# Next block's norm in two-chunk steps between the accumulator adds, ScalarE snapshots of shared products, last store in quarters

### What is the reference?

```python
x = L0_attn_x                                   # [32, 2048, 1024] f32
x = x + attn(layernorm(x))                      # chunked linear attention, gate, W_o, residual inside
h = layernorm(x) @ ternary(W1).T + b1           # 1024 -> 4096
x = x + gelu(h) @ ternary(W2).T + b2            # 4096 -> 1024, exact gelu
```

### What was edited?

`fchunks` becomes single steps: `fold_a` of two chunks each (twice), `fold_b`, `fold_c`; `fcenter` and `fnorm` work on two chunks instead of four. In the `f2` stages these steps are spread between the accumulator adds. At p = 1 ScalarE copies the shared products from PSUM to the SBUF tiles `t11`, `t22`, `t12` (`snap`); TensorE then waits for the copy (`s_ks`), and `part` adds the copy. The second statistics product goes behind the last `f2(3)` of the half. The last output chunk of the last block leaves in four stores. Semaphore counts (`s_op` 12 a block, `s_fcen` 8) follow.

```diff
@@ gpsimd
+                    if b == nblk - 1 and m == 3:
+                        for k, (s_e, d, t) in enumerate(((s_e11, m, 0), (s_e12, 4 + m, 0), (s_e22, 4 + m, 1),
+                                                         (s_e21, m, 1))):
+                            e.wait_ge(s_e, q + 1)
+                            e.dma_start(bass.AP(out_t, d * 128 * T + b * BLK + t * SUB, [[T, 128], [1, SUB]]),
+                                        acc[:, d, t * SUB:(t + 1) * SUB]).then_inc(s_outq[k], 16)
+                        continue
@@ tensor
-                        e.wait_ge((s_ka, s_kd)[p][key], 4 * (q // 8) + m + 1)
+                        e.wait_ge((s_ka, s_ks)[p][key], 4 * (q // 8) + m + 1)
...
+                        f2(3, q + m)
                         if p == 0 and b + 1 < nblk and m == 3:
                             fstats(b + 1, 1)
-                        f2(3, q + m)
@@ scalar
+            def snap(q, key):
+                m = q % 4
+                g = 8 * (q // 4) + 8
+                src, dst, s_done, s_gelu = {"1": (ga[q % 2], t11, s_q[1], s_g11), "5": (gc, t22, s_q[5], s_g22),
+                                            "U": (ga[q % 2], t12, s_q[6], s_g12)}[key]
+                e.wait_ge(s_done, q + 1)
+                e.wait_ge(s_gelu, g)
+                if m >= 1:
+                    e.wait_ge(s_kd[key], 4 * (q // 8) + m)
+                e.copy(dst[:], src[:]).then_inc(s_ks[key], 1)
...
                     if p == 0:
                         keep(q, "1")
+                    else:
+                        snap(q, "1")
                     gelu(g, "22")
                     gelu(g, "21")
...
-                    elif b + 1 < nblk:
-                        rows_rstd(b + 1)
+                    else:
+                        if b + 1 < nblk:
+                            rows_rstd(b + 1)
+                        snap(q, "5")
+                        snap(q, "U")
+                        for m in (1, 2, 3):
+                            snap(q + m, "1")
+                            snap(q + m, "5")
+                            snap(q + m, "U")
@@ vector: steps
-                e.tensor_tensor(ff4[:], lo, hi, ALU.add).then_inc(s_ff4, 1)
+                e.tensor_tensor(ff4[:, 2 * c:2 * c + 2, :], lo, hi, ALU.add).then_inc(s_ff4, 1)
...
-                e.tensor_tensor(acc_t(m, which), src[:], acc_t(m, which), ALU.add).then_inc(s_kd[key], 1)
+                snap, which, s_e = {"1": (t11, "11", s_e11), "5": (t22, "22", s_e22), "U": (t12, "12", s_e12)}[key]
+                e.wait_ge(s_ks[key], 4 * (q // 8) + m + 1)
+                e.wait_ge(s_e, q - 3)
+                e.tensor_tensor(acc_t(m, which), snap[:], acc_t(m, which), ALU.add).then_inc(s_kd[key], 1)
```

VectorE's order in the `f2` stages (steps for the next block stand in `if nxt:`, left out here):

```diff
@@ p == 0
                         resid(q, "1")
+                        fold_a(b + 1, 0, 0, 0)
                         fin(q, "11")
+                        fold_a(b + 1, 0, 0, 1)
                         resid(q, "5")
+                        fold_b(b + 1, 0, 0)
                         resid(q, "U")
-                        fchunks(b + 1, 0, 0)
+                        fold_c(b + 1, 0, 0)
                         fin(q, "12")
                         fin(q, "22")
+                        fold_a(b + 1, 0, 1, 0)
                         resid(q + 1, "1")
                         fin(q + 1, "11")
+                        fold_a(b + 1, 0, 1, 1)
                         fin(q, "21")
-                        fchunks(b + 1, 0, 1)
+                        fold_b(b + 1, 0, 1)
                         resid(q + 1, "5")
+                        fold_c(b + 1, 0, 1)
                         resid(q + 1, "U")
                         fin(q + 1, "12")
...
@@ p == 1
                         fin(q, "11")
+                        fcenter(b + 1, 0, 0)
                         part(q, "5")
+                        fcenter(b + 1, 0, 1)
                         part(q, "U")
-                        fcenter(b + 1, 0, 0)
                         fnorm(b + 1, 0, 0)
+                        fnorm(b + 1, 0, 1)
                         part(q + 1, "1")
                         fin(q, "12")
                         fin(q, "22")
-                        fcenter(b + 1, 0, 1)
+                        fcenter(b + 1, 1, 0)
                         fin(q + 1, "11")
+                        fcenter(b + 1, 1, 1)
                         fin(q, "21")
-                        fnorm(b + 1, 0, 1)
+                        fnorm(b + 1, 1, 0)
                         part(q + 1, "5")
+                        fnorm(b + 1, 1, 1)
                         part(q + 1, "U")
                         fin(q + 1, "12")
...
                         part(q + 3, "U")
+                        sums(b + 1, 1)
                         fin(q + 3, "12")
+                        sums(b + 1, 2)
+                        sums(b + 1, 4)
```

More of the change, by code:

```diff
@@ L144, in build_core_program @@
         s_out = [sem(f"s_out{m}") for m in range(4)]
+        s_outq = [sem(f"s_outq{k}") for k in range(4)]
         s_f = {p: sem(f"s_fp{p}") for p in range(1, 8)}
@@ L159, in build_core_program @@
         s_ka = {k: sem(f"s_ka{k}") for k in ("1", "5", "U")}
+        s_ks = {k: sem(f"s_ks{k}") for k in ("1", "5", "U")}
         s_kd = {k: sem(f"s_kd{k}") for k in ("1", "5", "U")}
@@ L351, in load_x @@
             def load_x(j):
-                e.wait_ge(s_fcen, 4 * j)
+                e.wait_ge(s_fcen, 8 * j)
                 e.dma_start(xb[:], bass.AP(xmid, j * BLK, [[T, 128], [128 * T, DC], [1, BLK]])).then_inc(s_fx, 16)
@@ L377, in gpsimd @@
                                 bass.AP(acc, m * BLK, [[DC * BLK, 128], [4 * BLK, 2], [1, BLK]])).then_inc(s_out[m], 16)
-            for m in range(4):
+            for m in range(3):
                 e.wait_ge(s_out[m], 16 * nblk)
+            e.wait_ge(s_out[3], 16 * (nblk - 1))
+            for k in range(4):
+                e.wait_ge(s_outq[k], 16)
         def tensor(e):
@@ L550, in f1 @@
                 if n == 0:
-                    e.wait_ge(s_op, 8 * b + {1: 1, 2: 2, 7: 4, 4: 5, 5: 6, 6: 7, 3: 8}[P])
+                    e.wait_ge(s_op, 12 * b + {1: 2, 2: 4, 7: 7, 4: 9, 5: 10, 6: 11, 3: 12}[P])
                 bank = fb if P == 2 else fc if P in (5, 3) else fa[g % 2]
@@ L680, in means @@
                 if j >= 1:
-                    e.wait_ge(s_fcen, 4 * (j - 1) + 2 * t + 2)
+                    e.wait_ge(s_fcen, 8 * (j - 1) + 4 * t + 4)
                 if n == 0:
@@ L830, in scalar @@
                         g = b * NQ + p * 8 + n
+                        if n == 0 and p == 0 and b >= 1:
+                            e.wait_ge(s_kd["1"], 4 * b)
+                            e.wait_ge(s_kd["5"], 4 * b)
+                            e.wait_ge(s_kd["U"], 4 * b)
                         e.wait_ge(s_f[1], g + 1)
@@ L915, in norm1 @@
                 e.tensor_tensor(xns[j % 2][:], xc[:], rows(rows_r, DC), ALU.mult).then_inc(s_xn, 1)
-            def fchunks(j, t, k):
[L918 to L934, removed]
-                e.tensor_tensor(ff4[:], lo, hi, ALU.add).then_inc(s_ff4, 1)
[L936 to L939, removed]
@@ new lines, in fold_a @@
+            def fold_a(j, t, k, c):
+                n = 2 * (2 * j + t) + k
+                if c == 0:
+                    if k == 0:
+                        if j == 0:
+                            e.wait_ge(s_fx0[t], 16)
+                            e.wait_ge(s_fold, 2 * (nsub - t))
+                        else:
+                            e.wait_ge(s_fx, 16 * j)
+                        if j >= 1 and t == 0:
+                            e.wait_ge(s_op, 12 * j)
+                        if 2 * j + t >= 1:
+                            e.wait_ge(s_fst, 2 * (2 * j + t))
+                    else:
+                        e.wait_ge(s_fsq, 2 * (2 * j + t) + 2)
+                    if n >= 1:
+                        e.wait_ge(s_ffold, n)
+                if k == 0:
+                    lo, hi = (xb[:, d:d + 2, t * SUB:(t + 1) * SUB] for d in (2 * c, 4 + 2 * c))
+                else:
+                    lo, hi = (fsq[:, d:d + 2, :] for d in (2 * c, 4 + 2 * c))
+                e.tensor_tensor(ff4[:, 2 * c:2 * c + 2, :], lo, hi, ALU.add).then_inc(s_ff4, 1)
@@ new lines, in fold_b, with fold_c @@
+            def fold_b(j, t, k):
+                n = 2 * (2 * j + t) + k
+                e.wait_ge(s_ff4, 3 * n + 2)
+                e.tensor_tensor(ff4[:, 0:2, :], ff4[:, 0:2, :], ff4[:, 2:4, :], ALU.add).then_inc(s_ff4, 1)
+            def fold_c(j, t, k):
+                n = 2 * (2 * j + t) + k
+                e.wait_ge(s_ff4, 3 * n + 3)
+                e.tensor_tensor(ffold[k][:], ff4[:, 0, :], ff4[:, 1, :], ALU.add).then_inc(s_ffold, 1)
+            def fchunks(j, t, k):
+                fold_a(j, t, k, 0)
+                fold_a(j, t, k, 1)
+                fold_b(j, t, k)
+                fold_c(j, t, k)
@@ L946, in fvar, with fcenter @@
                 e.tensor_tensor(rstd[t][:], bs[:], msq[:], ALU.subtract).then_inc(s_fvar, 1)
```

(122 more changed lines are left out.)

### What did one profiled run look like?

How to read it: one execution, slowest core, us unless ns; L and a number is a source line. 1 busy time by engine, 2 the same in 40 slices (tenths; PEclk the granted TensorE clock), 3 DMA queues, 4 the chain that set the end, 5 groups by cost and what they waited for, 6 DMA issues and landing times.

```text
span 2669.9 us, 40979 instructions; the slowest of 8 cores (2665.6 to 2669.9 us)
## 1 busy us (share of the span) xinstructions
PE 2578.2 (97%) x12486; PEld 1165.1 (44%) x12486; DVE 1658.6 (62%) x2188; ACT 1203.6 (45%) x1715; POOL 80.1 (3%) x120
## 2 busy tenths in 40 slices
PE   5999999999999999999999999999999999999998
PEld 2444444444444444444444444444444444444443
DVE  2554546777777784656656657657657657657544
ACT  2356554444555534453453452552552542642541
POOL 1000000000000000000000000000000000000000
PEclk8999999999999999999999999999999999999999
DMA  9566554555665413225225225224324323423322
GB/s 177 136 184 184 157 158 132 138 140 160 163 169 154 98 56 106 79 70 193 80 75 188 77 84 174 91 77 156 108 79 141 115 91 135 123 84 120 113 85 91
DMA packets 108369, 329.95 MB, mean 124 GB/s; under 512 B 8578, under 2 KB 25218, under 8 KB 99970
## 3 DMA queue, kind: packets, MB, share of 16 engines
q1 hardware_dynamic: 80706, 235.06, 29.1%
q0 software_dynamic: 27456, 92.28, 12.9%
HBM read 272.78 MB, written 65.01 MB: 127 GB/s over the span
## 4 chain that ended last, share of the span: by engine, by line
PE 85%; DVE 8%; issue 3%; ACT 2%; DMA 1%; DVEq 0%; POOL 0%; ACTq 0%; POOLq 0%
PE pb L585 19%; PE pv L554 12%; PE stsq L554 9%; PE pb L512 8%; PE psm L554 8%; PE pb L449 8%; PE pb L484 8%; PE pb L460 8%; DVE ff L935 3%; DVE ff L937 1%; DMA prep<-wk_n 1%; DVE acc L1178 1%; PE pv L499 1%; PE pv L471 1%; PE pb L415 1%
## 5 line engine op out<-in xcount | busy, mean ns | idle before, releaser
L585 PE MATMUL pb<-hop,wur 128*128 128x512 bf16 x3584 | 803.6, 382 | 37.7 <-DVE acc L1178 30.2
L585 PEld LDWEIGHTS pb<-hop,wur 128*128 128x128 fp8e4 x3584 | 350.3, 98 | 475.9 <-issue 70.9
L554 PE MATMUL pv<-xop,wur 128*128 128x512 f16 x1536 | 386.2, 379 | 0.0
L554 PE MATMUL stsq<-xop,wur 128*128 128x512 f16 x1024 | 262.4, 378 | 2.2 <-issue 1.4
L554 PE MATMUL psm<-xop,wur 128*128 128x512 f16 x1024 | 262.6, 379 | 1.2 <-ACT t L849 1.1
L484 PE MATMUL pb<-xns,wgs 128*128 128x512 bf16 x1024 | 241.5, 381 | 0.0
L554 PEld LDWEIGHTS pv<-xop,wur 128*128 128x128 fp8e4 x1536 | 146.8, 97 | 186.0 <-issue 15.8
L449 PE MATMUL pb<-xns,wa 128*128 128x512 bf16 x1024 | 225.2, 381 | 1.8 <-ACT wa L724 0.9
L512 PE MATMUL pb<-qs,wos 128*128 128x512 bf16 x1024 | 226.4, 379 | 0.2 <-DVE qs L1065 0.2
L460 PE MATMUL pb<-wvs,xns 128*128 128x512 bf16 x1024 | 223.6, 379 | 0.0
L1178 DVE TENSOR_TENSOR acc<-pb,acc 128x512 f32<-128x512 f32 x224 | 152.1, 687 | 107.8 <-PE pb L585 104.7
(11 more groups left out here) (124 smaller groups left out, 2855.8 us busy)
## 6 DMA issues: line engine op xcount, KB each, us to landing
wur<-wq SPq DMA_DIRECT2D x256, 448.0 KB, 3.5
stg<-wu_t SPq DMA_DIRECT2D x64, 1024.0 KB, 6.8
xf<-x_t SPq DMA_DIRECT2D x64, 512.0 KB, 5.1
out_t<-acc POOLq DMA_DIRECT2D x32, 1024.0 KB, 4.9
xmid<-xmo SPq DMA_DIRECT2D x16, 1024.0 KB, 11.3
xr<-xmid POOLq DMA_DIRECT2D x32, 512.0 KB, 6.3
wq<-wt POOLq DMA_DIRECT2D x32, 448.0 KB, 6.8
xb<-xmid POOLq DMA_DIRECT2D x7, 2048.0 KB, 22.0
```

Source lines behind the costliest of these rows:

```text
L554: mm = e.matmul(bank[:], w[:, OP[P], kc, :], xop[:, OP[P], kc, :], start=(P in (1, 2, 5) and kc == 0), stop=(kc == 3), skip_group_check=True)
L585: mm = e.matmul(bank[:], wur[unit_2(q, k // 4) % RING][:, OP[P], k % 4, :], hop[:, k, OP[P], :], start=(P in (1, 2, 5) and k == 0), stop=( ...
```

### What were the times without the change?

| | |
|---|---|
| time, median of 3 runs | 2670.53 us (2669.48 to 2670.75) |
| the profiled execution's own time | 2671.58 us |
| its span, slowest core | 2669.9 us (cores 2665.6 to 2669.9) |
| TensorE matmul busy (PE) | 2578.2 us, 97% |
| VectorE busy (DVE) | 1658.6 us, 62% |
| ScalarE busy (ACT) | 1203.6 us, 45% |
| granted TensorE clock, mean | 0.991 |
| a store of output, 1024 KB, issue to landing, median | 4.9 us |
| the last store issued at | 2662.5 us |

### What was expected?

The prediction took TensorE as the bound. First half 23, second half 2.5 and tail 1.7 us, less 0.2 us for the first snapshot's delay, gave 27 us saved, so 2643.5 us, range 2634 to 2660.

### Faster or slower?

Run time went down by 1.3%.

| | before | after |
|---|---|---|
| time, median | 2670.24 us | 2634.78 us |
| ratio, 95% interval | | 0.9867 (0.9854 to 0.9881) |
| span of the profiled execution, slowest core | 2669.9 us | 2633.1 us |
| TensorE / VectorE / ScalarE busy | 2578.2 / 1658.6 / 1203.6 us | 2567.1 / 1662.5 / 1258.9 us |
| granted TensorE clock, mean of that core | 0.991 | 0.995 |

The kernel became 35 us faster. Runs in which one die ran at a lower clock (one of 2693.2 us here) are left out of all medians and ratios.

The account below looks back on a forecast made before the run.

Parts of the forecast that it names:

- the whole sum at stake, apart from the tail: Feed-forward part: TensorE idles almost only for VectorE, about 43 us in all, in the seven blocks preparing a next block.
- A gain of 3.3 us a block in the first half: First half (p = 0): of about 4.0 us lost a block, single steps between adds save 3.3 us, 23 us in seven.
- stays nearly whole: First half: the 0.84 us wait before the first chunk's fourth product nearly all remains, as VectorE has the same work ahead.
- A net gain of 0.35 us a block in the second half: Second half (p = 1): net of waits removed and grown, about 0.35 us saved a block, 2.5 us in seven.
- bank-emptying wait of 0.75 us: Second half: TensorE's 0.75 us wait for the add that empties a bank goes, as ScalarE empties it.
- the first snapshot's delay of about 0.25 us: Second half: the first snapshot delays the layer-one add behind it by some 0.2 us, taken off once in the sum.
- The wait behind the center and scale steps: Second half: the 1.12 us wait stays and grows by about 0.4 us, as the second snapshot follows ScalarE's reciprocal root.
- A tail about 1.7 us shorter: Kernel's end: the last store carries a quarter of the bytes, perhaps 1.7 us less.

### Why the prediction came out 9 us short

Forecast was 2643.5 us, 27 us less than before; measured were 2634.8 us, 35 us less, inside the range of 2634 to 2660 but at its edge. The range held by the width of its lower side; nothing in the sum stood for the clock. The main cause of the outcome is the new order of VectorE's fold steps in the first half of each block, which takes away TensorE's waits there and, with the longest of them, a stretch at half clock: with the new first half alone put into the old kernel the time was 2635.1 us, and with the old first half put back into the new kernel it was 2670.3 us, as before.

- **That the 43 us of TensorE's waits for VectorE were "the whole sum at stake, apart from the tail": wrong, and the step that failed.** The sum put the clock at nothing. Waits fell from 42.9 to 16.2 us, 26.7 us; most of the rest is the clock of TensorE. Behind the longest wait (2.10 us, for an add queued behind a whole fold) the granted clock stood at 0.50 for about 3.4 us, and 32 matmuls took 8.75 instead of 7.07 us. That happened in five of seven stages on the slowest core, 5 x 1.68 = 8.4 us, and in none after the change. With only that fold moved behind two adds the kernel took 2647.35 us, 22.7 us less, where the wait itself is 7 x 2.1 = 14.7 us, and no half-clock stretch was left. The Trainium skill, "TensorE: Matmul & The Clock Gate", Part 1, says that a gate runs the array at 1.2 or 2.4 GHz by how busy it has been. This trace agrees on the two levels, 0.50 and 1.00 in the rows, and in the feed-forward part the low one came only behind the 2.10 us wait.
- **A gain of 3.3 us a block in the first half: the waits were right in kind and a little low in size.** They fell by 3.76 us in the block shown. That the 0.84 us wait "stays nearly whole" was wrong: 0.24 us is left. From the residual add to the adds that TensorE waits for there, VectorE needed 7.01 us before and 6.42 us after with the same work: the gaps of 0.1 us ahead of each dependent step are now filled with other work. With the half-clock stretch gone the half became 5.56 us shorter.
- **A net gain of 0.35 us a block in the second half: wrong in sign, small in size.** The half became 0.24 us longer in the block shown. The bank-emptying wait of 0.75 us went and the first snapshot's delay of about 0.25 us came, as forecast, though the forecast took it off once, and it came in each block. The wait behind the center and scale steps grew by 0.21 us (1.12 to 1.33), where 0.4 was forecast. What was missed is a new wait of 0.55 us at the seam between this half and the next block, for an add behind the last two sums of quarters.
- **A tail about 1.7 us shorter: right;** it was 1.9 us (8.65 to 6.77 us from the last add to the end).

Added up on the slowest core of either profile, from the first `f2` product of each half to that of the next: the seven first halves became 36.1 us shorter, the seven second halves 1.2 us longer and the last block 0.4 us longer; the part ahead of the first block's `f2` stage became 0.4 us shorter and the tail 1.9 us. That makes 36.8 us, as the spans have it (2669.9 to 2633.1). Of the 36.1 us, 26.0 are the waits of the seven first halves and 8.4 the clock; the other 1.7 us are small differences whose cause stays open. The snapshots and the second half's order cost about what the quartered store saves: in the kernel that had the new first half and none of these three the time was the same, 2635.1 us.

The Trainium skill, "Perfetto Trace Analysis", Optimizing Scalar/DVE Operations, says that when VectorE isn't saturated but causes bubbles on other engines, breaking up its instructions may let work finish sooner. The trace agrees in part: VectorE was 62% busy and caused the bubbles. But the same narrow steps left in a row brought nothing (ratio 0.9999), four-chunk first adds in the new places were as good as two-chunk ones (2635.0 and 2635.8 us), and one whole fold moved unbroken behind two adds brought 22.7 of the 35 us.

### What carries over to other kernels?

A wait of the matmul engine can cost nearly twice its length (here 2.10 us of wait and 1.68 us of clock), so after summing the waits read the granted clock of the stretch behind the longest ones; the loss is booked as busy time. When an engine off the critical path holds up short adds, first move its long work behind the next add that is waited for: here moving one call brought 23 of the 35 us. Look also at the seam, where work moved back meets the next stage's first adds.

### What did the hardware show that was not expected?

After a wait of 2.10 us TensorE ran at half clock in four or five of seven stages on each core, 35 of 56 in all, and at full clock in the others, in the same kernel and at the same place (8.75 and 7.07 us for 32 matmuls). With the old first half put back into the new kernel the wait at that place was 2.17 or 2.18 us, longer, and only 22 of 56 stages ran at half clock behind it. After the waits of 1.33 us that the change leaves, no core ran at half clock. What decides between the two cases at about 2.1 us these runs don't show. Cutting a four-chunk add of 2.28 us into two of two chunks costs little: the pair took 2.35 us back to back.
